# Graph layer, table-building stage: loads of x and weights wait for the ids, window bases computed ahead of the edge count, table bias step lag 2 to 4

## What was changed

SyncE and ScalarE issue x and the weights only after all six id loads have landed. VectorE does the `per_group` operations after the first 25 of the 50 operations that build `hot`, and copies `window_base` and `group_row` right after the 50th, ahead of the statistics of x. TensorE transposes `per_group` and spreads the base row ahead of the counting matmuls. The bias addition runs four tiles behind the normalisation.

```diff
 @block.sync
                 load_ids(sp, 0)
+                sp.wait_ge(meta_loaded, 16 * 6)
                 sp.dma_start(xs[:, 0:x_half, :], ...).then_inc(x_loaded, 16)
 @block.scalar
                 load_ids(act, 1)
+                act.wait_ge(meta_loaded, 16 * 6)
                 act.dma_start(xs[:, x_half:pl.WHOLE_N, :], ...).then_inc(x_loaded, 16)
 @block.tensor
-                pe.wait_ge(hot_ready, 1)
-                ... count_edges, 196 matmuls ...
-                last.then_inc(counted, 1)
                 pe.wait_ge(group_ready, 1)
                 ... four transposes of per_group -> group_turned ...
                 pe.wait_ge(row_ready, 1)
                 nc.tensor.matmul(base_ps, t.ones[0:1, :], group_row[:, 0, :],
                                  start=True, stop=True).then_inc(base_spread, 1)
+                pe.wait_ge(hot_ready, 1)
+                ... count_edges, 196 matmuls ...
+                last.then_inc(counted, 1)
                 pe.wait_ge(weights_scaled, 1)
 @block.vector
-                for b in range(NT):
-                    last = v.tensor_scalar(by_bucket[:, b], ..., float(b), None, ALU.is_equal)
-                last.then_inc(hot_ready, 1)
-                dve.wait_ge(x_loaded, 48)
-                repeat(dve, NT // pl.V, body)            # bn_stats, 50
+                for b in range(NT // 2):
+                    v.tensor_scalar(by_bucket[:, b], ..., float(b), None, ALU.is_equal)
                 dve.wait_ge(ends_turned, 1)
                 ... per_group, four operations -> group_ready ...
+                for b in range(NT // 2, NT):
+                    last = v.tensor_scalar(by_bucket[:, b], ..., float(b), None, ALU.is_equal)
+                last.then_inc(hot_ready, 1)
+                dve.wait_ge(group_turned, 1)
+                v.tensor_copy(t.window_base[:, :], row_ps[:, 0:EG])
+                v.tensor_copy(group_row ..., row_ps).then_inc(row_ready, 1)
+                dve.wait_ge(x_loaded, 48)
+                repeat(dve, NT // pl.V, body)            # bn_stats, 50
                 dve.wait_ge(stats_ready, NT)
                 ... mean, var, weights scaled, rstd ...
-                dve.wait_ge(group_turned, 1)
-                v.tensor_copy(t.window_base[:, :], row_ps[:, 0:EG])
-                v.tensor_copy(group_row ..., row_ps).then_inc(row_ready, 1)
-                staggered(dve, ROUNDS, [(0, normalise), (2, to_table), (0, aside)], UH)
+                staggered(dve, ROUNDS, [(0, normalise), (4, to_table), (0, aside)], UH)
```

More of the change, by code:

```diff
@@ L458, in _ @@
                 last.then_inc(ends_turned, 1)
+                pe.wait_ge(group_ready, 1)
+                for k in range(2):
+                    for half in range(2):
+                        last = nc.tensor.transpose(
+                            row_ps[:, (2 * k + half) * META:(2 * k + half + 1) * META],
+                            per_group[:, k, half:half + 1], t.ident[0:META, 0:META])
+                last.then_inc(group_turned, 1)
+                pe.wait_ge(row_ready, 1)
+                nc.tensor.matmul(base_ps, t.ones[0:1, :], group_row[:, 0, :],
+                                 start=True, stop=True).then_inc(base_spread, 1)
                 pe.wait_ge(hot_ready, 1)
@@ L476, in _ @@
                 last.then_inc(counted, 1)
[L478 to L487, removed]
                 pe.wait_ge(weights_scaled, 1)
@@ L536, in _ @@
                 by_bucket = t.hot.rearrange("p (g b j) -> p b g j", b=NT, j=J)
-                for b in range(NT):
-                    last = v.tensor_scalar(by_bucket[:, b], hi_bf[:, :].rearrange("p (g j) -> p g j", j=J),
-                                           float(b), None, ALU.is_equal)
-                last.then_inc(hot_ready, 1)
-                dve.wait_ge(x_loaded, 48)
[L543 to L547, removed]
-                repeat(dve, NT // pl.V, body)
+                for b in range(NT // 2):
+                    v.tensor_scalar(by_bucket[:, b], hi_bf[:, :].rearrange("p (g j) -> p g j", j=J),
+                                    float(b), None, ALU.is_equal)
                 dve.wait_ge(ends_turned, 1)
@@ L557, in _, with body @@
                                 ALU.subtract).then_inc(group_ready, 1)
+                for b in range(NT // 2, NT):
+                    last = v.tensor_scalar(by_bucket[:, b], hi_bf[:, :].rearrange("p (g j) -> p g j", j=J),
+                                           float(b), None, ALU.is_equal)
+                last.then_inc(hot_ready, 1)
+                dve.wait_ge(group_turned, 1)
+                v.tensor_copy(t.window_base[:, :], row_ps[:, 0:EG])
+                v.tensor_copy(group_row[:, :, :].rearrange("a k g -> a (k g)"),
+                              row_ps).then_inc(row_ready, 1)
+                dve.wait_ge(x_loaded, 48)
+                def body(i):
+                    for u in range(pl.V):
+                        v.bn_stats(stats[:, ds((i * pl.V + u) * 6, 6)],
+                                   t.nodes_flat[:, ds((i * pl.V + u) * pl.WM, D)]
+                                   ).then_inc(stats_ready, 1)
+                repeat(dve, NT // pl.V, body)
                 dve.wait_ge(stats_ready, NT)
@@ L594, in to_table @@
                                     ALU.add).then_inc(bm_ready[u], 1)
-                dve.wait_ge(group_turned, 1)
-                v.tensor_copy(t.window_base[:, :], row_ps[:, 0:EG])
-                v.tensor_copy(group_row[:, :, :].rearrange("a k g -> a (k g)"),
-                              row_ps).then_inc(row_ready, 1)
                 def aside(i, u):
```

## The computation

```python
h = relu(layernorm(x))                      # x: 6250 x 128
hidden = h[src] @ ni_w.T + ni_b + h[dst] @ nj_w.T + nj_b + edge @ e_w.T + e_b   # 100000 edges
logits = einsum(leaky_relu(hidden).reshape(E, 8, 16), attn_proj)
scores = softmax of logits over the edges that share src
msgs   = concat([h[dst], edge]) @ msg_w.T + msg_b, each head times its score
out    = x + segment_sum(msgs, src) @ out_w.T + out_b
# dst comes sorted; src does not
```

## Baseline

| what | value |
| --- | --- |
| median of three runs | 1994.35 us |
| profiled execution, its own time | 1999.63 us |
| span of its trace | 1997.3 us |
| TensorE / VectorE / ScalarE busy | 83% / 74% / 41% of the span |
| mean granted clock of TensorE | 0.961 |
| loads of the ids issued | 2.66 to 3.9 us |
| loads of x issued from | 3.99 us (SyncE), 4.20 us (ScalarE) |
| last of the weight and bias loads issued | 35.11 us |
| four operations on `per_group` (98x2) | 61.84 to 62.97 us |
| reciprocal `rstd`, last before the loop | 65.66 to 66.12 us |
| last bias addition of the loop | 141.80 us |
| first VectorE operation of the next stage | 145.62 us |

### One profiled run, no edit

One profiled execution on the slowest core, in us unless ns is written; L12 is line 12 of the kernel. 1 busy time (PEld: TensorE's weight loads), 2 busy tenths in 40 slices (PEclk: granted clock), 3 DMA queues, 4 the chain that ended last, 5 costly groups with the idle time before them and its releaser, 6 DMA issues. The chain is left out here.

```text
span 1997.3 us, 53387 instructions
## 1 busy us (share of the span) xinstructions
PE 1656.3 (83%) x13461; PEld 1338.0 (67%) x13462; DVE 1475.0 (74%) x3879; ACT 816.8 (41%) x1429; POOL 1159.2 (58%) x1711
## 2 busy tenths in 40 slices
PE   0869998898898888888888757888888856888886
PEld 0527776676676666666776646777777745777776
DVE  4547877777677677777676545888888897888886
ACT  0144444343344343334344325667666632222222
POOL 0006777777777777777777762222222216777775
PEclk9999999999999999999999878999999988999998
DMA  3035665555555555555555645666666627888783
GB/s 102 32 109 178 193 187 181 181 186 188 179 186 181 186 189 186 181 184 189 182 181 187 143 134 143 155 154 152 155 153 152 155 69 187 205 206 210 203 206 90
DMA packets 363287, 330.66 MB, mean 166 GB/s; under 512 B 36442, under 2 KB 311196, under 8 KB 363250
## 3 DMA queue, kind: packets, MB, share of 16 engines
q1 hardware_dynamic: 262290, 186.00, 36.3%
q0 software_dynamic: 37632, 112.05, 15.3%
q10 hardware_dynamic: 63328, 32.19, 6.3%
HBM read 208.06 MB, written 122.44 MB: 165 GB/s over the span
## 5 line engine op out<-in xcount | busy, mean ns | idle before, releaser
L819 POOL DMA_INDIRECT sorted_rows<-rows,place x784 | 790.7, 1009 | 255.7 <-issue 198.1
L931 PE MATMUL psum<-w_edge,feat_t 128*128 128x256 f32 x1568 | 494.3, 398 | 0.0
L872 ACT COPY rows<-psum 128x1024 f32<-128x1024 f32 x196 | 198.5, 1013 | 551.1 <-PE psum L937 343.0
L937 PE MATMUL psum<-windows,dst_hot_t 128*128 128x256 bf16 x2352 | 406.1, 281 | 0.0
L937 PEld LDWEIGHTS psum<-windows,dst_hot_t 128*128 128x128 bf16 x2352 | 232.6, 99 | 137.7 <-issue 10.8
L1554 PE MATMUL psum<-wm,one_s 128*128 128x136 f32 x1792 | 267.1, 292 | 45.9 <-DVE one_s L1572 39.7
L1539 POOL TENSOR_TENSOR wm<-msg,wm 128x512 f32<-128x512 f32 x224 | 235.8, 1059 | 102.5 <-ACT wm L1517 95.9
L1554 PEld LDWEIGHTS psum<-wm,one_s 128*128 128x128 f32 x1792 | 223.7, 191 | 89.2 <-issue 74.0
L931 PEld LDWEIGHTS psum<-w_edge,feat_t 128*128 128x128 f32 x1568 | 246.3, 196 | 12.3
L1197 POOL TENSOR_TENSOR rel_bf<-half,tile_base 128x4 bf16<-128x4 f32 x224 | 45.2, 202 | 316.2 <-DMA half<-sorted_rows 316.2
L1166 PE MATMUL psum<-nodes,one_t 128*128 x1792 | 221.7, 220 | 0.0
(11 more groups left out here) (177 smaller groups left out, 2799.2 us busy)
## 6 DMA issues: line engine op xcount, KB each, us to landing
half<-sorted_rows SPq DMA_DIRECT2D x448, 140.0 KB, 2.7
feat<-in_edge_attr SPq DMA_DIRECT2D x195, 256.0 KB, 3.0
msg<-sorted_rows ACTq DMA_DIRECT2D x224, 128.0 KB, 3.2
msg<-sorted_rows SPq DMA_DIRECT2D x224, 128.0 KB, 3.2
windows<-dst_table SPq DMA_DIRECT2D x196, 128.0 KB, 2.1
sorted_rows<-rows,place POOLq DMA_INDIRECT x784
dst_table<-bm_out SPq DMA_DIRECT2D x50, 128.0 KB, 1.7
node_a<-in_x SPq DMA_DIRECT2D x24, 128.0 KB
```

Of the source, the lines that this page charges most:

```text
L819: nc.gpsimd.indirect_dma_start(out=t.rows[:, :], out_offset=bass.IndirectOffsetOnAxis(ap=place[:, u, j:j + 1], axis=0), in_=rows[:, u, j * ...
L872: nc.scalar.copy(rows_view(u), prod_view(u)).then_inc(rows_ready[u], 1)
L931: last = nc.tensor.matmul(to, feat_t[:, u % 2, j * P:(j + 1) * P], t.w_edge[:, :], start=True, stop=not near)
L937: last = nc.tensor.matmul(to, dst_hot_t[:, u % 2, j * P:(j + 1) * P], part, start=False, stop=k == 2)
```

## A guess before measuring

The prediction took the first 145 us as one chain of ids, hot tile, count and loop. 3 us up to the first turn and 9 us in the loop made 12 us off 1994.35: 1982.5 us, between 1978 and 1990.

## On the chip

Faster: a run takes 0.55% less time than it did.

| | before | after |
| --- | --- | --- |
| median | 1994.35 us | 1984.78 us |
| ratio, 95% interval | | 0.9945 (0.9930 to 0.9959) |
| profiled execution, its own time | 1999.63 us | 1986.38 us |
| span of its trace | 1997.3 us | 1983.7 us |
| ids usable (cast of `meta_f`) | 26.07 us | 22.63 us |

The medians differ by 9.6 us. Of the 12.4 us by which the next stage begins earlier in the traces, 3.0 us were gained up to the first turn and 9.4 us in the loop. From the start of the next stage to the end of the span it is 1851.7 us before and 1850.5 us after: the later stages moved forward as a block, within 1.2 us.

The account below looks back on a forecast made before the run.

Parts of the forecast that it names:

- Ids: Head, VectorE's wait until 26.07 us: with x held, the two 194 KB loads land near 22 us, 4 us saved.
- Holding x costs nothing: Before the loop: x lands near 37 us and VectorE is ready near 64 us, so holding x costs nothing.
- The new order around the count: Around the count: 2.7 us put ahead, 1.8 us removed behind; count starts near 50.7 us, first turn near 80 us.
- Loop: Loop over 50 tiles, 59 us: lag four ends VectorE's holding of normalisation, saving 9 of TensorE's 12.4 us of waiting.
- The other side: Head and loop: ids no earlier, loop bound by copies at the old rate; about 1997 us, no separate chance given.
- The sum: Whole kernel: 12 us off 1994.35 us, giving 1982.5 us; chance of faster 0.88.

## Afterwards

### Why the prediction came out as it did

The main cause of the measured gain is the lag of the bias addition: 9.2 us with the lag alone, against 11.0 us (8.2 to 14.0) for the whole change, both by the ratio of the timed runs. VectorE runs its program in order, and with a lag of two it had to wait for a tile still in flight through TensorE and ScalarE before it could normalise the next one, while TensorE waited for that one, 12.4 us over 50 tiles. With the lag changed to four and nothing else, that wait vanished and the kernel took 9.2 us less (5.6 to 12.6). With everything else changed and the lag left at two, the wait was 12.2 us again and the kernel took 2.8 us less (0.2 to 5.6). The second, smaller cause is that the ids were usable 3.4 us earlier with x held back.

- **Ids.** The prediction read the 23 to 27 GB/s between 18 and 25 us as two 194 KB loads on one DMA engine and expected the ids at 22 us with x held back, 4 us earlier. They came at 22.63 us, 3.4 us earlier. A part of the miss is in the division: a KB of the profile is 1024 bytes, so the two loads are 397,000 bytes and take 15.9 us at 25 GB/s, not 15.5 us. That they lay on one engine was an inference from a rate. Two readings now bear it out: the mean busy share of the 16 DMA engines was 0.06 while only these loads ran, and with 96 + 1 rows instead of 97 the ids were usable at 8.04 us. How x slowed that engine, by sharing its queue or the memory behind it, was not separated.
- **Holding x costs nothing.** It expected VectorE to be ready for the loop near 64 us, well before TensorE. VectorE normalised its first tile at 63.52 us, and TensorE turned it at 79.96 us. The prediction's times for x do not fit each other (11 us of loading from 22 us on end at 33 us, and it wrote 37 us). In the trace DMA ran at 307 GB/s from 24 to 36 us, and VectorE started on x at 50.17 us without waiting, so nothing hung on it.
- **The new order around the count.** The prediction put 2.7 us ahead of the count and took 1.8 us away behind it, a net loss of 0.9 us, with the count from 50.7 us. The 2.7 us came as forecast (28.62 us from the ids to the count, 25.90 us in the old order); the count began at 51.25 us because the ids were 0.6 us late. Behind the count 2.3 us went away instead of 1.8 us, so the net loss is 0.4 us. That the first turn came at 79.96 us for the 80 us forecast is luck in part: late ids and a larger saving behind the count cancelled. With x held and the old order kept the turn came at 79.41 us.
- **Loop.** It counted 9 of the 12.4 us of waiting, because ScalarE's copies and the two projection banks would come close to limiting. The loop became 9.4 us shorter. The cause was right; the share of 9 in 12.4 was a judgement and not worked out. Of the two limits named, the bank shows: TensorE waits 3.0 us for the bias addition that frees it. ScalarE shows in its relu rather than its copies: the weight loads wait 15.8 us for relu, most of it under running matmuls. What was not named is TensorE itself, recorded busy in 45.1 of the 49.1 us of the loop, so little idle time is left to win there.
- **The other side.** It was that the ids would land no earlier and the loop be bound by the copies at the old rate. Neither happened: every kernel that held x and kept the ids in 97 rows had them at 22.5 to 22.6 us, and TensorE was busy for 18.4 of 20 us of the loop instead of 16.2. Its price of 1997 us counted the 2.7 us ahead of the count alone; with the 1.8 us that the prediction itself took away behind it, it would have been near 1995 us.
- **The sum.** 12 us were forecast. The two traces show 12.4 us up to the next stage, and the timed runs 9.6 us by the medians and 11.0 us by the ratio (8.2 to 14.0). The rest lies within what executions of one kernel differ by (1981.74 to 1986.38 us for the changed one), and no later stage shows a cause for it.

What the prediction left unasked is larger than what it sized: why the ids needed 22 us even with x out of the way. It had the answer in hand, 388 KB on one engine, and took it as given. The changed kernel with the ids cut at row 96 was 29.2 us faster than the kernel before (24.4 to 34.0), more than twice the gain of the change alone; 14.6 us of that came on top of the change, by the start of the next stage. With the ids so spread, not holding x gave the same start of the next stage within 0.2 us.

### What to carry to other kernels

In a software-pipelined loop, an in-order engine that does both the first and the last step of a tile needs a lag longer than the tile's trip through the other engines. Here the first tile of the kernel before took 2.8 us from its normalisation (82.34 us) to its bias addition (85.11 us), which is more than two tiles at 1.17 us a tile; four was enough, and three was not run. Look for the engine in the middle waiting on the first step while the engine that does it waits on the last. When a transfer is late, first read the rate at which it ends: here a tail at about a twelfth of the earlier rate (25 against 300 GB/s), with a mean busy share of 0.06 over 16 engines, was a load that did not spread. Cutting its 97 rows into 96 and 1 brought the ids 14.6 us forward, where clearing x out of their way had brought 3.4 us.

### What the runs showed of the hardware

- Two loads of 97 rows of 2 KB moved at 23 to 27 GB/s together, with a mean busy share of 0.06 over 16 DMA engines; the same data in 96 rows and 1 row moved together with the other id loads at up to 355 GB/s.
- TensorE's granted clock fell from 2.4 to 1.2 GHz for a few microseconds right after a count of some 29 us in which it was busy for some 1.75 of every 2 us, once a wait of about 1 us had come between count and loop. This happened in three of four traces with such a wait and, with the lag at four, cost about 1 us (projections of 1.42 and 1.49 us instead of 0.81 us). In the four traces without the wait the clock stayed at 1.00 over the whole loop. That the wait is the cause is not shown.
- One step of VectorE's program order moved by two tiles was worth 9 us. The 2.7 us of work put ahead of TensorE's count, with 2.3 us taken away behind it, cost 0.4 us.
